# Two-layer graph attention with top-2 experts on eight cores: the gates' bias in one matmul over four term blocks, mask sums and skip addition moved

### What is the reference?

```python
def _moe(tokens, router_w, w1, b1, w2, b2):          # 8 experts, top 2
    logits = tokens @ router_w.T
    probs = softmax(logits)
    rw, re = top_k(probs, 2)
    rw = rw / maximum(rw.sum(-1, keepdims=True), 1e-12)
    combine = zeros((N, E)).at[arange(N)[:, None], re].set(rw)
    out = tokens                                     # the skip addition
    for e in range(E):
        h = gelu(tokens @ w1[e] + b1[e])
        y = h @ w2[e] + b2[e]                        # b2: the gates' bias
        out = out + combine[:, e:e + 1] * y
    return out

def _L1_gnn_ref(h, adj, W, a):
    Wh = h @ W
    e = leaky_relu(Wh @ a[:128] + (Wh @ a[128:]).T, 0.2)
    scores = where(adj > 0, e, -9e15)                # the mask sums
    return elu(softmax(scores) @ Wh)

x = x + _L0_gnn_ref(layernorm(x), adj, ...)
x = x + _moe(layernorm(x), ...)
x = x + _L1_gnn_ref(layernorm(x), adj, ...)
x = x + _L1_ffn_ref(layernorm(x), ...)
```

### Which lines change?

- `gate_terms` and all that is read from it get a fourth block of 32 columns. The first cast writes the first fp16 term into blocks 0 and 3. `b2_split` has one tile of 128 partitions: the fp16 high part of `b2` in blocks 0 to 2, the low part in block 3. One matmul with a contraction over 128 partitions replaces the two over 96. `b2a` is loaded four times instead of three.
- The mask sums of the first 512 columns (`SCORES_AT` 0) go from expert 1 to expert 7 of the third group.
- `skip_gp` adds in four 128x128 pieces instead of one 128x512, and the ones in the group loop wait until the gate terms of their group are cut.
- The two functions that keep TensorE's clock use 3 x 128 columns in place of 4 x 96.

```diff
--- before.py
+++ after.py
@@ -25,7 +25,8 @@
 ADJ_RING = 3
 QUAD = 32
 TERMS = 3
-TALL = QUAD * TERMS
+QUADS = TERMS + 1
+TALL = QUAD * QUADS
 OWN = 2
 CORES = TILES // OWN
 
@@ -82,7 +83,7 @@
         b1a = sb("b1a", [P, EXPERTS])
         b1b = sb("b1b", [P, 2 * EXPERTS])
         b2a = sb("b2a", [TALL, D])
-        b2_split = sb("b2_split", [TALL, 2, D], f16)
+        b2_split = sb("b2_split", [TALL, D], f16)
         ident16 = sb("ident16", [P, P], f16)
         pick_row = sb("pick_row", [TALL, EXPERTS])
         pick = sb("pick", [TALL, EXPERTS, P], f16)
@@ -264,7 +265,7 @@
 
         def keep_clock_pe(pe, b, times):
             for _ in range(times):
-                pe.matmul(bank[b][0:TALL, 0:GROUP * TALL], gate_terms[:, 0, :], gate_terms[:, :, :],
+                pe.matmul(bank[b][0:TALL, 0:TERMS * TALL], gate_terms[:, 0, :], gate_terms[:, 0:TERMS, :],
                           start=True, stop=True)
 
 
@@ -721,10 +722,13 @@
         def gate_term(k):
             return gate_terms[:, :, QUAD * k:QUAD * k + EXPERTS]
 
+        first_terms = gate_terms[:, :, :].rearrange("p u (q w) -> p u q w", w=QUAD)[:, :, 0:QUADS:TERMS, 0:EXPERTS]
+
 
         def gate_cut_dve(dve, i):
             held(dve, (gate_step, GATE_STEPS * (i + 1)), (terms_turned, i), (terms_made, 1))
-            dve.tensor_copy(gate_term(0), gate_slot[:, :, :]).then_inc(gate_cut, 1)
+            dve.tensor_copy(first_terms, gate_slot[:, :, :].unsqueeze(2).broadcast_to([P, GROUP, 2, EXPERTS]))\
+               .then_inc(gate_cut, 1)
             held(dve, (gate_cut, TERMS_STEPS * i + 1))
             dve.tensor_tensor(gate_rest[:, :, :], gate_slot[:, :, :], gate_term(0), ALU.subtract).then_inc(gate_cut, 1)
             held(dve, (gate_cut, TERMS_STEPS * i + 2))
@@ -750,13 +754,14 @@
 
 
         def b2_split_act(act):
-            held(act, (rest_loaded, 144))
-            act.activation(b2_split[:, 0, :], b2a[:, :], ACT.Copy).then_inc(b2_hi, 1)
+            held(act, (rest_loaded, 160))
+            act.activation(b2_split[:, :], b2a[:, :], ACT.Copy).then_inc(b2_hi, 1)
 
 
         def b2_split_dve(dve):
             held(dve, (b2_hi, 1))
-            dve.tensor_tensor(b2_split[:, 1, :], b2a[:, :], b2_split[:, 0, :], ALU.subtract).then_inc(b2_lo, 1)
+            last = slice(QUAD * TERMS, TALL)
+            dve.tensor_tensor(b2_split[last, :], b2a[last, :], b2_split[last, :], ALU.subtract).then_inc(b2_lo, 1)
 
 
         def bias2_turn_pe(pe, b, tiles):
@@ -779,10 +784,11 @@
             mm.then_inc(b2_ready, 1)
 
 
-        def skip_gp(gp, i, g):
-            held(gp, (pre.centred, GROUP * (i + 1)))
-            gp.tensor_tensor(x[:, bass.ts(g, GROUP), :], x[:, bass.ts(g, GROUP), :], pre.xn[:, :, :], ALU.add)\
-               .then_inc(skip_added, 1)
+        def skip_gp(gp, i, g, *behind):
+            held(gp, (pre.centred, GROUP * (i + 1)), *behind)
+            for u in range(GROUP):
+                tile = gp.tensor_tensor(x[:, GROUP * g + u, :], x[:, GROUP * g + u, :], pre.xn[:, u, :], ALU.add)
+            tile.then_inc(skip_added, 1)
 
 
         def bias2_dve(dve, b, tiles, *x_ready):
@@ -835,8 +841,7 @@
             m, out_bank = EXPERTS * g + e, bank[OUT_OF_GROUP[g]]
             if e == 0:
                 held(pe, (rows_copied, g + 1), (b2_lo, 1), (w2a_loaded, 16), (out_added, g - 1))
-                for k in range(2):
-                    pe.matmul(out_bank[:, :], b2_split[:, k, :], gate_rows[:, g % 2, :], start=k == 0, stop=False)
+                pe.matmul(out_bank[:, :], b2_split[:, :], gate_rows[:, g % 2, :], start=True, stop=False)
             held(pe, (weighed, m + 1))
             pe.matmul(out_bank[:, :], w2a[:, e, :], hid[e % H_RING], start=False, stop=e == EXPERTS - 1)\
               .then_inc(mixed_in, 1)
@@ -869,7 +874,7 @@
         def w_a_pe(pe):
             pe.wait_ge(at[0].s["normed"], TILES)
             pe.wait_ge(g_loaded, 64)
-            pe.wait_ge(rest_loaded, 144)
+            pe.wait_ge(rest_loaded, 160)
             pe.matmul(bank[6][:, 0:2], wT, acol[:, :], start=True, stop=True).then_inc(w_a_ready, 1)
 
 
@@ -1127,7 +1132,7 @@
         POST_AT_LAST = {"stats": 1, "turn": 4, "hi": 4, "lo": 4, "b": 5, "wh": 6}
         W1B_HI_AT = {(2, 5): 0, (2, 7): 1}
         W1B_LO_AT = {(2, 8): 0, (3, 0): 1, (3, 3): 2, (3, 5): 3}
-        SCORES_AT = {(2, 1): 0, (LAST, 2): 1, (LAST, 6): 2}
+        SCORES_AT = {(2, 7): 0, (LAST, 2): 1, (LAST, 6): 2}
 
 
         def pre_bank(g):
@@ -1583,7 +1588,7 @@
 
         def hold_clock_pe(pe, b, times):
             for _ in range(times):
-                pe.matmul(bank[b][:, 0:GROUP * TALL], ident16[:, :], gate_terms[:, :, :], start=True, stop=True)
+                pe.matmul(bank[b][:, 0:TERMS * TALL], ident16[:, :], gate_terms[:, 0:TERMS, :], start=True, stop=True)
 
 
         block = ctx.enter_context(nc.Block())
@@ -1608,7 +1613,7 @@
                     for dst, name in ((b1a[:, :], "b1a"), (b1b[:, :], "b1b"), (b2b[:, :], "b2b"), (acol[:, :], "acol")):
                         sp.dma_start(dst, a[name]).then_inc(rest_loaded, 16)
                     sp.wait_ge(terms_made, 2)
-                    for k in range(TERMS):
+                    for k in range(QUADS):
                         sp.dma_start(b2a[QUAD * k:QUAD * k + EXPERTS, :], a["b2a"]).then_inc(rest_loaded, 16)
                     for dst, name in ((gbias[:, :], "bg"), (gbias2[:, :], "gate_bias")):
                         sp.dma_start(dst, a[name].partition_broadcast(P)).then_inc(rest_loaded, 16)
@@ -1674,7 +1679,7 @@
                 if g < LAST:
                     gate_exp_gp(gp, g + 1)
                 if 0 < g < LAST:
-                    skip_gp(gp, g + 1, g + 1)
+                    skip_gp(gp, g + 1, g + 1, (gate_cut, TERMS_STEPS * (g + 2)))
             last_rstd_gp(gp)
             norm_neg_gp(gp, post, GROUPS + LAST, LAST)
             last_centre_gp(gp)
```

### Where does the old version spend its time?

One profiled execution on the slowest core, in us unless ns is written; L12 is line 12 of the kernel. 1 busy time (PEld: TensorE's weight loads), 2 busy tenths in 40 slices (PEclk: granted clock), 3 DMA queues, 4 the chain that ended last, 5 costly groups with the idle time before them and its releaser, 6 DMA issues. The chain is left out here.

```text
span 256.7 us, 4869 instructions; the slowest of 8 cores (255.6 to 256.7 us)
## 1 busy us (share of the span) xinstructions
PE 234.6 (91%) x1579; PEld 160.4 (62%) x1579; DVE 198.6 (77%) x622; ACT 153.2 (60%) x266; POOL 121.5 (47%) x168
## 2 busy tenths in 40 slices
PE   1999789999999998999989999999989989799795
PEld 1756547787777766777767644444534534696694
DVE  1988999888989899998968369788489477747553
ACT  1456677567676875768676684544535727763451
POOL 2799999766566898564010601562463060300100
PEclk9999999999999999999999999999999999999999
DMA  6974656264443504860000000000000000000000
GB/s 161 285 240 167 245 186 210 124 246 167 163 166 111 193 26 163 274 220 1 3 0 0 4 0 0 3 0 1 3 1 0 1 0 3 1 3 0 0 3 20
DMA packets 6798, 21.78 MB, mean 85 GB/s; under 512 B 1491, under 2 KB 4214, under 8 KB 4470
## 3 DMA queue, kind: packets, MB, share of 16 engines
q1 hardware_dynamic: 6624, 21.28, 24.6%
q10 hardware_dynamic: 150, 0.20, 0.4%
HBM read 21.35 MB, written 0.13 MB: 84 GB/s over the span
## 5 line engine op out<-in xcount | busy, mean ns | idle before, releaser
L461 POOL TENSOR_SCALAR mask_slot<-slotA 128x256 bf16<-128x256 int32 x56 | 65.1, 1162 | 22.2 <-DVE mx L507 19.1
L548 ACT ACTIVATE pT<-bank 128x512 f16<-128x512 f32 x64 | 38.0, 597 | 30.7 <-PE bank L530 30.4
L570 PE MATMUL bank<-pT,v 128*128 128x256 f16 x384 | 51.4, 273 | 0.0
L543 DVE TENSOR_TENSOR pT<-bank,pT 128x512 f16<-128x512 f32 x64 | 42.8, 684 | 9.0 <-ACT pT L548 8.0
L486 PE MATMUL bank<-xT,tT 128*128 128x512 f16 x192 | 44.1, 379 | 0.3 <-DVE tT L399 0.3
L530 PE MATMUL bank<-ident,z 128*128 128x128 f32 x256 | 38.4, 274 | 4.8 <-DVE pT L543 4.0
L570 PEld LDWEIGHTS bank<-pT,v 128*128 128x128 f16 x384 | 37.5, 98 | 3.8
L530 PEld LDWEIGHTS bank<-ident,z 128*128 128x128 f32 x256 | 29.6, 140 | 10.7 <-issue 5.9
L841 PE MATMUL bank<-hid_ring,w2a 128*128 128x512 f32 x64 | 33.7, 611 | 2.4 <-DVE hid_ring L830 2.2
L507 DVE CUSTOM_DVE_ANT_0 z<-bank,mask_slot 128x512 f32<-128x512 f32 x56 | 35.2, 683 | 0.6
L816 ACT ACTIVATE hid_ring<-bank,b1a 128x512 f32<-128x512 f32 x32 | 21.9, 687 | 19.3 <-PE bank L809 18.9
(11 more groups left out here) (220 smaller groups left out, 372.8 us busy)
## 6 DMA issues: line engine op xcount, KB each, us to landing
slotA<-in_adj SPq DMA_DIRECT2D x16, 1024.0 KB, 6.3
x<-in_x SPq DMA_DIRECT2D x4, 256.0 KB, 5.2
w1b_raw<-in_w1b SPq DMA_DIRECT2D x1, 1024.0 KB, 10.3
w2b<-in_w2b SPq DMA_DIRECT2D x1, 1024.0 KB, 12.3
raw<-in_w1a SPq DMA_DIRECT2D x1, 512.0 KB, 7.6
w2a<-in_w2a SPq DMA_DIRECT2D x1, 512.0 KB, 7.5
raw<-in_wqkv ACTq DMA_DIRECT2D x1, 192.0 KB, 4.6
out<-x SPq DMA_DIRECT2D x1, 128.0 KB, 1.8
```

Of the source, the lines that this page charges most:

```text
L461: return eng.tensor_scalar(mask_of(n)[:, cols], adj_slot[:, n % ADJ_RING, cols], 0.0, MASKED, ALU.is_le, ALU.mult)
L543: eng.tensor_tensor(pT16[:, u // 2, keys, 1, rows], src, pT16[:, u // 2, keys, 0, rows], ALU.subtract).then_inc(A.s[f"spilled{q % 2}"], 1)
L548: eng.activation(pT16[:, u // 2, keys, 0, rows], src, ACT.Copy).then_inc(A.s["spilled_hi"], 1)
L570: mm = pe.matmul(bank[6 + w][:, 0:PAIR * P], v16[:, j, s, :], pT16[:, w, j, t, :], start=j == 0 and n == 0, stop=j == TILES - 1 and n == 2)
```

### How long did it take before?

| | before |
|---|---|
| time, median of 3 runs | 258.63 us (258.39 to 258.76) |
| the profiled execution's own time | 258.58 us |
| its span, slowest core | 256.7 us (others from 255.6) |
| granted TensorE clock, cores | 0.993 to 1.000 |
| PE busy | 234.6 us, 91% |
| DVE busy | 198.6 us, 77% |
| ACT busy | 153.2 us, 60% |
| POOL busy | 121.5 us, 47% |
| L841 PE, second product of an expert, 128x512 f32 x64 | 33.7 us, mean 611 ns |
| L830 DVE, weighting, 128x512 f32 x32 | 21.6 us, mean 679 ns; 9.5 us idle before, for L823 |
| L823 PE, spreading, 96x512 f16 x32 | 11.9 us, mean 381 ns |

### Did it help?

Run time went down by 1.2%.

| | before | after |
|---|---|---|
| time, median of 5 runs (range) | 258.73 us (258.39 to 258.78) | 255.57 us (255.13 to 256.12) |
| ratio, 95% interval | | 0.988 (0.9868 to 0.9891) |
| profiled execution's own time | 258.58 us | 255.13 us |
| span of its slowest core | 256.7 us (core 6) | 253.3 us (core 5) |
| granted TensorE clock, cores | 0.993 to 1.000 | 0.993 to 1.000 |

The kernel is 3.2 us faster, 1.2%.

The account below looks back on a forecast made before the run. TensorE was taken to set the pace between 160 and 217 us, with VectorE ending the waits that matter. Gains 0.8 + 1.1 + 0.6 = 2.5 us, less 0.3, gave 2.2 us: 256.4 us, between 255.5 and 257.6.

Parts of the forecast that it names:

- Mask sums: Third group, between post statistics and the weighting TensorE waits for: moving them into VectorE's later idle time gains 1.1 us.
- Skip addition: Group loop: GpSimd's addition holds VectorE about 1 us; four pieces behind the gate terms gain 0.6 of 0.77 us.
- 0.77 us of listed waits: TensorE's waits of 0.42 us at 176.19 and 0.35 us at 196.90, partly paid for GpSimd's addition holding VectorE.
- Bias in one pass: TensorE's bias passes: the second costs 0.22 us in each of four groups, all counted, 0.7 to 0.9 us gained.
- The small costs: The wider cast and the larger fill: under 0.1 us each, mostly off the path.
- What was held back: 0.3 us given back for small waits that surface once TensorE runs earlier.
- The strongest way to the other side: Four additions delay last and next first weighting in two groups, about 1.5 us each; sums' slot lost: 259.3 us; slower 0.04.

### Why was the prediction right, and too small?

The prediction was 256.4 us, 2.2 us less than before; the kernel took 255.57 us, 3.2 us less, 0.07 us inside the lower end of the range of 255.5 to 257.6. That it lies inside is in part luck: two of the five runs are below 255.5 us, and too little for the skip addition was partly made good by too much for the bias. The main cause is what it named: VectorE no longer does the mask sums, and is no longer held by GpSimd's skip addition, at places where TensorE waits for it. With the mask sums alone put back the kernel took 256.58 us, with the skip addition alone put back 257.12 us, with the bias alone in two passes again 256.12 us. By the ratios these cost 1.0, 1.4 and 0.3 us, the last not clear of the noise. By TensorE's starts, from the scores of tile 11 in the first attention to its last matmul and in the mean of the cores, they cost 1.17, 1.76 and 0.76 us, and the whole change gives 3.27 us. (The first two are a little below the distances named further on, because the new kernel has a delay on one core, and 0.04 us between tiles 12 and 13, that these runs do not all have.) The times carry besides what lies ahead of tile 11, which differs by over 1 us from core to core in every kernel.

**Mask sums, 1.1 us forecast: 1.23 us.** VectorE did them between the post statistics and the weighting that TensorE needed next, and had 2.20 us of idle time six experts later. Put back, they brought the wait of 1.16 us back exactly, with the rest of the change in place. The idle time was real: the moved sums cost nothing even when GpSimd stretched one of them from 0.69 to 1.44 us.

**Skip addition, 0.6 us forecast: 1.85 us** in the three places where it acts. This is the term that was mis-sized, in two ways.

- Between the experts the prediction took 0.6 of 0.77 us of listed waits. They cost 0.65 us twice. A wait on TensorE is counted from the modelled end of the matmul before, and that lies behind the earliest next start: a 128x512 fp16 matmul is listed with 0.38 us, while the next one starts 0.22 us after it. So each wait is listed about 0.16 us too short and a shorter one not at all. In starts: before, the distance around the first wait was 0.79 us (175.40 to 176.19), in the new kernel it is 0.21 us (174.66 to 174.87), which is 0.58 us for a wait listed as 0.42. Most of the rest of each 0.65 us is that the matmuls right behind a wait start farther apart (0.97 us behind the second wait, 0.86 us where there is none).
- The prediction followed the addition only in the group loop, where it also moves. The function also serves group 0, in the first attention. There the pieces alone act: VectorE's addition to `x` went from 1.51 to 0.69 us. With group 0's addition alone put back to one piece the kernel took 256.74 us, and TensorE's step from tile 11 to tile 12 went from 8.22 to 8.77 us, within 0.02 us on all cores.

**Pieces or place.** The prediction gave both credit for the group loop. There the place does it all: one whole addition behind the gate terms leaves every distance between the experts as it is with four pieces. Pieces at the old place gave back 0.16 and 0.15 us of the 0.65, since three of the four small gate operations with two SBUF operands are held there (0.30, 0.46 and 0.43 us where 0.16 to 0.19 is normal). In the attention the pieces do it all: one long VectorE operation gets in behind the first piece, and GpSimd waits instead (2.51 us for the four pieces, which take 1.70 us where VectorE does not hold them).

Which operations are held agrees with the Trainium skill, "SBUF — State Buffer", section "Who interferes with whom": a VectorE instruction with two SBUF inputs contends with a GpSimd instruction that reads SBUF, and one with at most one SBUF input outside the 2-port modes does not. Here the reduction and the reciprocal stayed at 0.17 and 0.18 us beside the pieces, and the weighting, which has one operand in PSUM, at 0.67 us beside the moved pieces. Held were the mask sums, three of the gates' four small operations with two SBUF inputs (the fourth ran at 0.18 us) and, as that section also allows for `tensor_scalar`, the `gm_sum` operation (1.17 us).

**Bias in one pass, 0.7 to 0.9 us forecast: 0.48 us of passes, less 0.15 us.** The price of one pass, 0.22 us, was right; the count was not. The prediction let all four groups pay since the passes are on TensorE's queue. In group 0 the next matmul waits for VectorE anyway (0.20 us listed in the new kernel), and the distance to the next bias product stayed at 15.78 us. In the last group the chain that TensorE waits for, from ScalarE's copy of the sum over statistics to GpSimd's centring, does not start at the bias product, and the distance shrank by 0.04 us (0.03 in the run with two passes). Groups 1 and 2 gave 0.20 and 0.24 us. Against that, four term blocks made the step in the first attention 0.15 us longer (8.07 to 8.22 us); with the whole skip addition it was 0.24 us (8.53 to 8.77). That the kernel with two passes lost 0.76 us in the mean of the cores, close to the forecast, is chance: some 0.46 us of it is the delay of 0.37 us that two gate operations brought on 7 cores in one group and on 4 in the next, against 1 core in one group of the new kernel, and that the prediction did not have.

**The small costs, under 0.1 us each.** The wider cast takes 0.19 us for 0.17, and the scores of tile 11 start at 93.2 us in the mean of the cores before and after, so nothing ahead of them became longer.

**What was held back, 0.3 us for new waits.** The only ones that came are those that swallowed the bias term: TensorE's last-group waits of 0.37 and 0.70 us are as before.

**The strongest way to the other side** was 259.3 us: four pieces hold VectorE longer than one and delay the last weighting of a group and the first of the next, about 1.5 us each in two groups. Its sum does not come out (1.5 us twice, with the gain of the bias alone kept, is about 260.8 us; 259.3 us takes 1.5 us once), and nothing of it came: beside the pieces the weighting took 0.67 and 0.68 us, as elsewhere.

**Left open.** The longer step in the first attention with four blocks lies in one place. VectorE's operation on the low part took 0.29 us on partitions 96 to 127 and 0.37 us on 0 to 95 in the kernel with two passes, but with four blocks it and the one behind it start only when the operation ahead has ended, where with three they start 0.07 to 0.08 us before that; up to the mask work behind them it is 1.71 against 1.57 us on every core, and with the whole skip addition 1.71 against 1.47. The operation now starts at partition 96 and its neighbours at 0; whether that is the reason was not tested. Nor did any run take the delay of 0.37 us away by itself.

Two times seem to disagree: the kernel with a late but whole skip addition everywhere took 255.72 us, no more than the new kernel, and the run with only group 0's addition whole 256.74 us. From the scores of tile 11 to the end they take the same, 157.15 and 157.17 us. Their profiled executions (255.49 and 256.79 us) differ ahead of it, where the two are alike: tile 11's scores start at 93.0 us in the mean of the cores in the one and at 93.6 us in the other, whose slowest core had a granted clock of 0.91 from 20 to 40 us, where the other seven had 1.00, and took 2.0 us more than they did from its first scores to tile 11. Whether the same holds for the executions that were not traced is not known.

### What carries over to other kernels?

- Size a wait on TensorE by the distance between starts, with and without the wait, rather than by the listed idle time; here 0.42 us listed was 0.58 us. For a few tenths of a microsecond, compare a stage from start to start on all cores rather than the time of the slowest.
- A saving on the busiest engine counts only in the stages in which nothing else ends the next wait: of four equal savings of 0.22 us two were seen.
- A function that is changed is to be followed to every place that calls it. Next to a GpSimd operation with SBUF operands, look at which VectorE operations have two: here it paid to move it away from a run of short ones, and to cut it where one long one came.

### What did the runs show of the hardware?

- A VectorE operation of 128x4 elements took 1.17 us beside a GpSimd addition of 1.27 us and 0.17 us without it. Cut in four, the GpSimd addition took 1.70 us where VectorE had operations with one SBUF operand, and 2.51 and 3.09 us beside ones with two: the wait goes to either side.
- Two of the gates' short operations (L660, L663) took 0.41 and 0.39 us instead of 0.19 and 0.24 on single cores, and TensorE then waited 0.33 us more. They run beside GpSimd's centring of the post norm, whose four pieces take 1.79 us together on cores without the delay and 1.74 us on those with it: one of the two engines waits for the other. Before, it hit 2 of 8 cores in the second group, after 1 of 8, and with the bias in two passes and the rest as after 7 of 8, and 4 of 8 in the third. On cores with the delay and without it the first of the two starts 0.92 to 0.94 us behind the centring, so what decides is not seen in the trace; where it started 1.53 us behind, the delay never came. Equal instructions on eight cores can so differ by 0.37 us.
